# The base layer's bias added by VectorE as it reads the banks, instead of by a matmul per bank

## The edit

In passes 16 to 30 the bias matmul is left out, and VectorE reads the banks of all four tiles with a `tensor_tensor` add of `bias_sb`, a copy of the bias block on all 128 partitions, fetched by a DMA for each pass into one of two buffers. ScalarE no longer reads banks in these passes. Pass 31 keeps the bias matmul and ScalarE's reads. The residual additions of the second tile in each group of four move from one pass to the next, behind VectorE's reads of that pass.

```diff
@@ buffers and semaphores
+    bias_sb = [tl.take(128, [512], BF16) for _ in range(2)]
...
+    s_bias = [sem("bias_block0"), sem("bias_block1")]
@@ block_read
-            if n == GL or ti % 2 == 0:
+            if n == GL or (stage == "o" and ti % 2 == 0):
                 na += 1
                 block_read[(n, ti)] = (s_bva, na)
@@ tail_loads, behind the four weight loads of a pass
+            if FA <= n < GL:
+                if n >= FA + 2:
+                    g.wait_ge(*block_read[(n - 2, passes[n - 2][2][3])])
+                g.dma_start(out=bias_sb[n % 2][:], in_=bbase_d[b, :].partition_broadcast(128)).then_inc(s_bias[n % 2], 16)
@@ pe_close
-            t.matmul(pbank(n, ti), hg[:, (ti % 4) * 128:(ti % 4 + 1) * 128], bflat_b[:, b * 512:(b + 1) * 512],
-                     start=False, stop=False)
-            t.matmul(pbank(n, ti), ident_b[0:NOB, b:b + 1].to_broadcast([NOB, 128]), bbase_b[:],
-                     start=False, stop=True).then_inc(s_done)
+            m = t.matmul(pbank(n, ti), hg[:, (ti % 4) * 128:(ti % 4 + 1) * 128], bflat_b[:, b * 512:(b + 1) * 512],
+                         start=False, stop=(n < GL))
+            if n == GL:
+                m = t.matmul(pbank(n, ti), ident_b[0:NOB, b:b + 1].to_broadcast([NOB, 128]), bbase_b[:],
+                             start=False, stop=True)
+            m.then_inc(s_done)
@@ act_block, act_even
-        if n in (FA, FB):
-            s.wait_ge(s_kept[ti // 4], 64)
...
-            if ti % 2 == 0:
+            if passes[n][0] == "o" and ti % 2 == 0:
                 act_block(s, n, ti)
@@ dve_block
+        if n >= FA:
+            v.wait_ge(s_bias[n % 2], 16 * ((n - FA) // 2 + 1))
+        if n in (FA, FB):
+            v.wait_ge(s_kept[tiles[0] // 4], 64)
         for ti in tiles:
-            if ti % 2 == 1:
+            piece = o_sb[:, ti, b * 512:(b + 1) * 512]
+            if n >= FA:
                 v.wait_ge(s_done, block_done[(n, ti)])
-                if n in (FA, FB):
-                    v.wait_ge(s_kept[ti // 4], 64)
-                v.tensor_copy(out=o_sb[:, ti, b * 512:(b + 1) * 512], in_=pbank(n, ti)).then_inc(s_bvd)
+                v.tensor_tensor(out=piece, in0=pbank(n, ti), in1=bias_sb[n % 2][:], op=ALU.add).then_inc(s_bvd)
+            elif ti % 2 == 1:
+                v.wait_ge(s_done, block_done[(n, ti)])
+                v.tensor_copy(out=piece, in_=pbank(n, ti)).then_inc(s_bvd)
@@ tail_dve; i counts passes from 8 (tiles 0 to 3) or 16 (tiles 4 to 7)
                 if i == -1:
                     dve_ln3(v, grp)
                     dve_x1(v, t0)
+                elif i == 0:
                     dve_x1(v, t0 + 1)
-                elif i in (0, 1):
-                    dve_x1(v, t0 + 2 + i)
+                    dve_x1(v, t0 + 2)
+                elif i == 1:
+                    dve_x1(v, t0 + 3)
```

## The computation

```python
x1 = x + layernorm(attention(layernorm(x)) @ w_o)
xf = layernorm(x1)
combine = ...                    # weights of the 2 best of 8 experts, from xf @ W_router.T
h = einsum('nd,erd->ner', xf, A_stack) * combine[..., None]
lora_out = einsum('ner,eor->no', h, B_stack) * 2.0
base_out = xf @ W_base.T + b_base
out = x1 + layernorm(base_out + lora_out)
```

## Baseline

| | before |
|---|---|
| time, median of 3 runs | 2661.77 us (2656.27 to 2663.25) |
| profiled execution, its own time | 2652.84 us |
| span of its slowest core (core 2) | 2651.2 us |
| spans of the 8 cores | 2630.3 to 2651.2 us |
| mean granted TensorE clock, by core | 0.978 to 0.989 |
| PE busy (matmul) | 2482.2 us, 94% |
| PEld busy (weight load) | 1173.0 us, 44% |
| DVE busy (VectorE) | 1250.8 us, 47% |
| ACT busy (ScalarE) | 1045.0 us, 39% |
| POOL busy (GpSimd) | 161.6 us, 6% |

### Its profile

The page is one execution under the profiler, slowest core; times in us unless marked ns, Lnnn a source line. Parts: engine busy times, 40 slices in busy tenths (PEclk is TensorE's granted clock), DMA queues, the critical chain, the costliest instruction groups (busy, mean ns, idle before and its releaser), DMA issues.

```text
span 2651.2 us, 39576 instructions; the slowest of 8 cores (2630.3 to 2651.2 us)
## 1 busy us (share of the span) xinstructions
PE 2482.2 (94%) x13775; PEld 1173.0 (44%) x14010; DVE 1250.8 (47%) x1995; ACT 1045.0 (39%) x1192; POOL 161.6 (6%) x310
## 2 busy tenths in 40 slices
PE   1899998999999999999999998999999999999995
PEld 1555565344444444444444443444444444444442
DVE  3564124567666666666666667111551164113114
ACT  3555111666666666666666666000030023002103
POOL 0000000000000000000000000000000000000000
PEclk8888999999999999999999999999999999999998
DMA  9741713856545655565456551454674486347746
GB/s 216 183 184 64 132 37 50 107 81 90 77 72 78 90 73 74 78 90 81 72 74 90 79 72 64 158 167 153 212 238 153 143 256 220 112 143 231 231 141 207
DMA packets 62031, 336.25 MB, mean 127 GB/s; under 512 B 7432, under 2 KB 11792, under 8 KB 30736
## 3 DMA queue, kind: packets, MB, share of 16 engines
q0 software_dynamic: 43840, 248.67, 45.1%
q1 hardware_dynamic: 18000, 85.02, 10.0%
HBM read 422.93 MB, written 92.27 MB: 194 GB/s over the span
## 4 chain that ended last, share of the span: by engine, by line
PE 82%; ACT 7%; issue 4%; DVE 3%; DMA 3%; ACTq 0%; DVEq 0%; SPq 0%
PE psum L1179 32%; PE psum L839 8%; PE psum L784 7%; PE psum L434 6%; PE psum L857 6%; PE psum L844 5%; PE psum L806 4%; ACT pool L943 4%; PE psum L414 4%; PE psum L797 3%; DMA pool<-xb 2%; DVE pool L1000 2%; PE psum L386 1%; DMA pool<-x_kept 1%; PE psum L1198 1%
## 5 line engine op out<-in xcount | busy, mean ns | idle before, releaser
L1179 PE MATMUL psum<-pool 128*128 128x512 bf16 x4011 | 884.5, 379 | 4.5
L943 ACT ACTIVATE pool<-psum,pool 128x1024 bf16<-128x1024 f32 x512 | 562.0, 1115 | 389.7 <-PE psum L844 306.6
L1179 PEld LDWEIGHTS psum<-pool 128*128 128x128 bf16 x4096 | 398.4, 98 | 479.8 <-issue 4.5
L1000 DVE TENSOR_TENSOR pool<-pool 128x1024 f32<-128x1024 f32 (+2 forms) x480 | 586.6, 1222 | 30.9 <-ACT pool L943 9.8
L839 PE MATMUL psum<-pool 128*128 128x512 bf16 x1022 | 270.1, 379 | 49.1 <-ACT pool L943 48.3
L784 PE MATMUL psum<-pool 128*128 128x512 bf16 x1121 | 286.6, 379 | 5.1 <-ACT pool L896 0.7
L1364 DVE CAST pool<-psum 128x512 bf16<-128x512 f32 x62 | 41.1, 688 | 523.9 <-PE psum L1179 269.5
L1287 ACT CAST pool<-psum 128x512 bf16<-128x512 f32 x66 | 36.9, 585 | 617.6 <-PE psum L1179 321.5
L857 PE MATMUL psum<-pool 128*128 128x512 bf16 x931 | 246.2, 380 | 4.3 <-ACT pool L943 0.7
L434 PE MATMUL psum<-pool 128*128 128x384 bf16 x1024 | 174.6, 333 | 0.5 <-ACT pool L494 0.5
L784 PEld LDWEIGHTS psum<-pool 128*128 128x128 bf16 x1152 | 112.4, 98 | 138.0 <-issue 3.1
(11 more groups left out here) (171 smaller groups left out, 1672.1 us busy)
## 6 DMA issues: line engine op xcount, KB each, us to landing
pool<-wo_bf POOLq DMA_DIRECT2D x64, 1024.0 KB, 5.2
pool<-wbt_bf POOLq DMA_DIRECT2D x64, 1024.0 KB, 5.5
pool<-xb SPq DMA_DIRECT2D x32, 1024.0 KB, 7.1
wo_bf<-wo POOLq DMA_DIRECT2D x32, 1024.0 KB, 15.6
wbt_bf<-wbt POOLq DMA_DIRECT2D x32, 1024.0 KB, 15.4
pool<-wqb POOLq DMA_DIRECT2D x48, 384.0 KB, 10.4
pool<-xb SPq DMA_DIRECT2D x32, 512.0 KB, 9.6
out<-pool SPq DMA_DIRECT2D x32, 512.0 KB, 6.8
```

The lines of the kernel that those rows point to most:

```text
L943: s.activation(out=PT_buf[i % 4][:], in_=bank(2 * (i % 2), 2), func=AF.Exp, bias=negB2[h % 2][:], scale=CSCALE).then_inc(s_exp)
L1000: v.tensor_tensor(out=acc_b[:] if kt == KT - 1 else acc_f[:], in0=PT_buf[(i - 1) % 4][:] if kt == 1 else acc_f[:], in1=PT_buf[i % 4][:], o ...
L1179: m = t.matmul(pbank(n, ti), out_all[:, k, ti * 128:(ti + 1) * 128], w_buf[q][:, k2, :], start=(k == 0), stop=(stage == "o" and k == NH - 1))
```

## A guess before measuring

TensorE was taken to set the pace in the last third of the kernel. 2661.8 - 25 (bias matmuls gone) + 2 (stalls) = 2639 us, range 2630 to 2651 us.

## Measured

The kernel now needs 0.68% less time.

| | before | after |
|---|---|---|
| time, median of 17 runs each | 2661.59 us | 2645.14 us |
| ratio, with its 95% interval | | 0.9932 (0.9907 to 0.9957) |
| profiled execution, its own time | 2652.84 us | 2645.44 us |
| span of its slowest core | 2651.2 us (core 2) | 2643.9 us (core 5) |
| spans of the 8 cores | 2630.3 to 2651.2 us | 2608.3 to 2643.9 us |

The ratio leaves out disturbed executions, which the medians hold. The first four experiments ran on one chip and the last two on another; there the kernel before takes some 2642 us, and each ratio is to the kernel before on the same chip.

A forecast was written before the change was run, and what follows sets the result against it.

The forecast's parts named there:

- The close of a pass: TensorE's small matmuls ending each of 15 passes: 2.55 us falls to 0.88, 1.67 us less per pass, 25 us in all.
- VectorE's dearer reads: Four bank reads with an add instead of two copies, 0.69 us each: 1.3 us more per pass, off the path.
- the 2 us allowed for stalls: Allowance of 2 us added to the forecast time, with the reordered residual additions around pass 17 named as the risk.
- VectorE's two residual additions in a row behind pass 16: About 18 us each plus a 5 us block: 41 us after pass 16's end, banks needed at about 46 us.
- The way to the other side: Second half's layer norm: doubled additions delay transposes some 8 us in three passes, eating the gain, 2662 us; same: chance 0.12.

The follow-up runs named there:

- The first four experiments: Kernel before without the bias matmuls, 0.9908; the change with the old order of additions, 0.9915, with four x buffers, 0.9899, with bias fetched for two blocks only, 2622.6 us.
- the last two: The change with no further edit, 2621.3 us, ratio 0.9920, and the change with four buffers for the x chunks, 2614.3 us, ratio 0.9893.

## Review

### Why the prediction was right in direction and 6 us too optimistic

**The main cause** of the gain is what the prediction named: 60 bias matmuls no longer stand in TensorE's stream, which sets the pace of the last third. The close of a pass was to shrink from 2.55 us to 0.88 us; it measures 0.87 us. Fifteen closes are then worth 15 x 1.68 = 25 us. With these matmuls alone left out of the kernel before, its time fell to 0.9908 of what it was (interval 0.9890 to 0.9925), some 24 us. With the whole change and four buffers for the chunks of x, which leaves no wait before the transposes, it fell to 0.9893 (0.9876 to 0.9910), 28 us; both intervals hold the 25 us, which are 0.9905. The first of these runs still held waits of its own, up to 6.2 us on its slowest core, so it may understate the gain. The interval of the whole change (0.9907 to 0.9957) lies under 1, so the kernel is faster, by 0.7%.

**VectorE's dearer reads** were to be off the path, at 0.69 us each. They cost 683 ns, the same as a copy from a bank. The Trainium skill, "VectorE: DVE Perf Modes", section "Why PSUM operands drop a tier", says that PSUM's single read port keeps operations that read it from the fastest modes, and fp32 at the base rate. This trace agrees as far as it goes: a copy from a bank (685 to 688 ns) is no quicker than the add (683 ns). That the two more reads per pass are off the path is not shown; the rivals below bear on it.

**The step that failed is the 2 us allowed for stalls.** The prediction saw the danger, VectorE's two residual additions in a row behind pass 16, but gave each 18 us, 41 us with the bank reads before them, against 46 us until TensorE needs pass 17's banks. On core 5, the slowest, the reads of pass 16's banks and of pass 17's were 2179.08 - 2129.69 = 49.4 us apart, because the two additions took 44.4 us instead of 36. Of these, 16.3 us were waits for chunks of the residual x, which a DMA brings in pieces of 1,024 columns, four to a tile. The chunks had two buffers, so only two were fetched ahead while VectorE stood waiting for pass 16 to end, and the other six came at the DMA's pace. TensorE was ready at 2174.3, 45.1 us after the close of pass 16 began, and waited until 2180.5. On the eight cores the second of pass 17's four reads, on which the first half of these transposes hangs, ended 44.9 to 52.5 us after that close began. The wait also costs more than its length: the clock was at 0.50 behind it, the lower level of 1.2 GHz (core 5, 2180 to 2184 us).

With four buffers for these chunks (and the store of tile 3's rows moved ahead of them, which was not tried apart), the two additions took 27.5 us, no core waited before these transposes, and the kernel took 2614.3 us against 2621.3 us for the change, side by side on one chip. So the late VectorE cost some 7 us at the end, not 2: 25 less 7 is 18 us, in line with what was measured first (0.9932, 18 us) and again (0.9920, 21 us), within their intervals.

**Rivals.** The new order of the additions is not to blame by itself: with the old order put back in the change the wait left tile 5's transposes and appeared before tile 4's, 1.8 to 8.2 us on all eight cores, at a ratio of 0.9915. The four bank reads and the copies of the bias are not needed for a wait: with the bias matmuls alone left out of the kernel before, so with two reads by VectorE, no copies and the old order, four cores waited 1.5 to 6.2 us. Without the copies of passes 18 and later, six of eight cores of the change still waited 3.6 to 5.5 us. What remains is the chunks of x: with four buffers the waits are gone although the new order, the four reads and the copies are all there. VectorE had been just in time (in the kernel before, its first read of pass 16's banks ended as late as 0.2 us ahead of the transposes that need it), and a faster TensorE found it late. In the old order, four reads and the copies turned waits on four cores into waits on eight, so they add to the wait; how much each adds was not isolated.

**The way to the other side**, waits of 8 us in each of three passes, did not come: with the change no core waited more than 6.7 us in all.

**What stays open** is the clock in the first profile of the change: cores 4 and 5 ran at a granted clock of about 0.8 from 2180 to 2350 us after their waits. At 0.81 for some 160 us that is, as an estimate, 160 x 0.19 = 30 us, and with the wait of 6.2 us about the 35.6 us between core 5 and core 6 (2643.9 against 2608.3 us). No run shows that the wait brought it, and much speaks against it. In the same profile cores 2 and 7 waited longer, 6.7 and 6.4 us, and ran on at 1.00 within some 15 us; in a second profile of the change, on another chip, waits of up to 5.5 us were followed by at worst 0.94 over 60 us. And cores 0 to 3 of the first profile had such a stretch near the start, some 2 ms ahead of these waits (0.81 from 180 to 240 us on all four), as had cores 2 and 3 of the kernel before; no profile of a later run shows one. So in both profiled executions behind the first table the slowest core had lost time to such a stretch (30 us by the estimate above; in the kernel before, 20.3 us from core 0 to core 2), and that the first ratio fits 25 less 7 may be luck in part. The runs behind 0.9920 are free of it: the mean granted clock of each of their cores is 0.983 or more.

### What to carry to other kernels

Work taken off the pacing engine is worth what its stream gets shorter by, here 0.42 us per matmul and not the 0.22 us of an ordinary one: read it from the start of the first to the start of what follows. Then look at every engine that was "just in time" for it: its margin shrinks by what was saved, and here VectorE, which waited for loads with two buffers, could not catch up. Count how many loads can be in flight while their reader is made to wait; moving the reader only moved the stall here.

### What the runs showed of the hardware

An 8-row matmul between 128-row ones cost 0.42 us, nearly twice the 0.22 us of an ordinary step. In the close of a pass before, on core 5, the weight loads (first lines) stand beside the matmuls (last lines):

```profile
2126.20 0.09 PEld L1198 LDWEIGHTS psum<-pool 8*128 8x128 bf16 x1 [0.42 <-issue]
2126.52 0.10 PEld L1196 LDWEIGHTS psum<-pool 128*128 128x128 bf16 x1 [0.23 <-issue]
```

```profile
2126.21 0.39 PE L1198 MATMUL psum<-pool 8*128 8x512 bf16 x1
2126.53 0.39 PE L1196 MATMUL psum<-pool 128*128 128x512 bf16 x1
```

The loads start 10 ns ahead of their matmuls, for the 8-row and for the 128-row operand next to it; with the 8-row ones gone, the close's first load starts 0.2 us ahead (2128.99 for a matmul at 2129.20), under the stream. Per bank this made 0.64 us of two matmuls, and 0.22 us of the one that is left. A step of 0.32 us is the 0.22 us of the stream and a load's 0.09 to 0.10 us, which fits loads that are no longer hidden; that this is the cause is argued and not shown. The 8-row load itself is no shorter (91 ns against 96). The Trainium skill, "TensorE: Matmul & The Clock Gate", section "LDWEIGHTS (loading the stationary operand)", says that a load's time goes by its columns and not by its rows; the 91 and 96 ns agree. Whether the few rows or the broadcast of one column made the loads start late, no run tells apart.

The clock fell in two ways. Right after 6.2 us without work on core 5 the granted clock was 0.50 from 2180 to 2184 us, the lower level, and 32 transposes took 3.57 us instead of 1.95. In the long stretch on cores 4 and 5 the granted clock was 0.81, which is neither the upper level (2.4 GHz) nor the lower (1.2 GHz) all the time: 64 matmuls took 16.8 us (2212.27 to 2229.07 on core 5), 0.263 us each, where they step at 0.216 at a granted clock of 1.00 (96 from 2130.07 to 2150.79). The same 0.81 stands in the kernel before, on core 2 near the start:

```profile
120.00:150.00 30.00, 29.61 (x223) 0.81 0.82 233
150.00:180.00 30.00, 29.61 (x257) 0.81 0.48 185
180.00:210.00 30.00, 29.61 (x206) 0.81 0.22 76
210.00:240.00 30.00, 29.61 (x240) 0.81 0.36 135
```

That core has the longest span (2651.2 us); core 0, at a granted clock of 1.00 in the last three of these stretches, takes 2630.9 us. Such a stretch is no part of the change.
